# Pairwise dot products: one TensorE loop without peeled turns, first row group of 8 units, last 8 units stored whole, rows from GpSimd alone

### What is the reference?

```python
# x: (16384, 32, 128) float32
dot = jnp.einsum('bnd,bmd->bnm', x, x)
iu, ju = jnp.triu_indices(32, k=1)
flat = dot[:, iu, ju]          # (16384, 496)
```

### Which lines change?

TensorE runs one loop over all 32 turns; what was special in the first turn is done by semaphores that are raised ahead (`copied` by the four slots, `second_loaded` with each whole load). The first load and the last come in two parts of one unit each. `packed` is flat, so that a group can have another width. The first group has 8 units, 15 groups of 16 follow, and the last 8 units are stored whole. All 496 row stores are issued by GpSimd; the sync engine issues loads and whole stores.

```diff
--- before.py
+++ after.py
@@ -27,21 +27,20 @@
 LOAD_RING = 4
 RING = LOAD_RING * UNITS_PER_LOAD
 TURNS = UNITS // RING
-LAST_PARTS = 2
 SLOTS = 4
-FIRST_PARTS = 4
 COPIERS = 2
 
 UNITS_PER_GROUP = 16
-GROUPS = UNITS // UNITS_PER_GROUP
+FIRST_UNITS = 8
+WHOLE_UNITS = 8
 PACKS = 2
-TURN = PACKS * UNITS_PER_GROUP
+GROUP_TURN = PACKS * UNITS_PER_GROUP
+GROUP_TURNS = (UNITS - FIRST_UNITS - UNITS_PER_GROUP - WHOLE_UNITS) // GROUP_TURN
 TILES_PER_GROUP = UNITS_PER_GROUP * TILES_PER_UNIT
-GROUP_SIZE = PAIRS * SAMPLES_PER_TILE * TILES_PER_GROUP
-WHOLE_UNITS = 5
+FIRST_TILES = FIRST_UNITS * TILES_PER_UNIT
 WHOLE_TILES = WHOLE_UNITS * TILES_PER_UNIT
-LAST_TILES = TILES_PER_GROUP - WHOLE_TILES
+TILE_SIZE = PAIRS * SAMPLES_PER_TILE
 OUT_SIZE = PAIRS * (BATCH - WHOLE_TILES * SAMPLES_PER_TILE)
 
 
@@ -59,168 +58,153 @@
             return ctx.enter_context(nc.semaphore(name))
 
         x = ctx.enter_context(nc.sbuf_tensor("x", [DIM, RING, UNIT_COLS], fp32))
-        packed = ctx.enter_context(nc.sbuf_tensor("packed", [PARTITIONS, PACKS, ABOVE, TILES_PER_GROUP], fp32))
+        packed = ctx.enter_context(nc.sbuf_tensor("packed", [PARTITIONS, PACKS, ABOVE * TILES_PER_GROUP], fp32))
         whole = ctx.enter_context(nc.sbuf_tensor("whole", [PARTITIONS, WHOLE_UNITS, ABOVE, TILES_PER_UNIT], fp32))
         gram = ctx.enter_context(nc.psum_tensor("gram", [PARTITIONS, SLOTS, UNIT_DOTS], fp32))
 
         x_loaded = [sem(f"x_loaded{b}") for b in range(LOAD_RING)]
-        first_loaded = [sem(f"first_loaded{n}") for n in range(FIRST_PARTS + 1)]
-        last_loaded = [sem(f"last_loaded{n}") for n in range(1 + LAST_PARTS)]
+        second_loaded = {b: sem(f"second_loaded{b}") for b in (0, LOAD_RING - 1)}
         dots_ready = sem("dots_ready")
 
         copied = [sem("dve_copied"), sem("act_copied")]
         stored = [sem(f"stored{b}") for b in range(PACKS)]
-        sp_stored = sem("sp_stored")
         whole_stored = [sem(f"whole_stored{n}") for n in range(WHOLE_UNITS)]
 
         block = ctx.enter_context(nc.Block())
...
         @block.tensor
         def _(pe):
-            products(pe, 0, True, False)
-            with pe.Fori(1, TURNS - 1) as turn:
-                products(pe, turn, False, False)
-            products(pe, TURNS - 1, False, True)
...
+            with pe.Fori(0, TURNS) as turn:
+                for b in range(RING):
+                    load, unit = divmod(b, UNITS_PER_LOAD)
+                    if unit == 0:
+                        pe.wait_ge(x_loaded[load], turn * 16 + 16)
+                    elif load in second_loaded:
+                        pe.wait_ge(second_loaded[load], turn * 16 + 16)
+                    for n in range(COPIERS):
+                        pe.wait_ge(copied[n], turn * RING + b + 1)
+                    for t in range(TILES_PER_UNIT):
+                        for half in range(TILE_COLS // PAIR_COLS):
+                            cols = slice(t * TILE_COLS + half * PAIR_COLS, t * TILE_COLS + (half + 1) * PAIR_COLS)
+                            own = gram[half * PAIR_COLS:(half + 1) * PAIR_COLS, b % SLOTS, t * PAIR_COLS:(t + 1) * PAIR_COLS]
+                            last = nc.tensor.matmul(
+                                own.rearrange("p (m j) -> p m j", j=FEATS)[:, :, 1:],
+                                x[:, b, cols],
+                                x[:, b, cols].rearrange("p (m j) -> p m j", j=FEATS)[:, :, 1:],
+                                start=True, stop=True)
+                    last.then_inc(dots_ready, 1)
+        def in_group(buffer, tiles, rows, n):
+            group = packed[rows, buffer, 0:ABOVE * tiles].rearrange("p (j t) -> p j t", t=tiles)
+            return group[:, :, n * TILES_PER_UNIT:(n + 1) * TILES_PER_UNIT]
+        def copy_unit(copy, own, unit, slot, place):
+            for s in range(2 * own, 2 * own + 2):
+                rows = slice(s * FEATS, (s + 1) * FEATS)
+                source = gram[rows, slot, :].rearrange("p (t m j) -> p m j t", m=2, j=FEATS)[:, s % 2, 1:, :]
+                done = copy(place(rows), source)
+            done.then_inc(copied[own], 1)
+        def copy_group(eng, copy, own, before, buffer):
+            for n in range(UNITS_PER_GROUP):
+                eng.wait_ge(dots_ready, before + n + 1)
+                copy_unit(copy, own, before + n, n % SLOTS,
+                          lambda rows: in_group(buffer, TILES_PER_GROUP, rows, n))
+        def copy_all(eng, copy, own):
+            eng.sem_inc(copied[own], SLOTS)
+            for k in range(FIRST_UNITS):
+                eng.wait_ge(dots_ready, k + 1)
+                copy_unit(copy, own, k, k % SLOTS, lambda rows: in_group(1, FIRST_TILES, rows, k))
+            copy_group(eng, copy, own, FIRST_UNITS, 0)
+            eng.wait_ge(stored[1], ROWS * 16)
+            copy_group(eng, copy, own, FIRST_UNITS + UNITS_PER_GROUP, 1)
+            with eng.Fori(1, GROUP_TURNS) as turn:
+                eng.wait_ge(stored[0], turn * ROWS * 16)
+                copy_group(eng, copy, own, turn * GROUP_TURN + FIRST_UNITS, 0)
+                eng.wait_ge(stored[1], turn * ROWS * 16 + ROWS * 16)
+                copy_group(eng, copy, own, turn * GROUP_TURN + FIRST_UNITS + UNITS_PER_GROUP, 1)
+            eng.wait_ge(stored[0], GROUP_TURNS * ROWS * 16)
+            copy_group(eng, copy, own, UNITS - WHOLE_UNITS - UNITS_PER_GROUP, 0)
+            for n in range(WHOLE_UNITS):
+                eng.wait_ge(dots_ready, UNITS - WHOLE_UNITS + n + 1)
+                copy_unit(copy, own, UNITS - WHOLE_UNITS + n, n % SLOTS, lambda rows: whole[rows, n, :, :])
 
         @block.vector
         def _(dve):
-            copy_units(dve, nc.vector.tensor_copy, 0, 0, True, False)
-            with dve.Fori(1, UNITS // TURN - 1) as turn:
-                copy_units(dve, nc.vector.tensor_copy, 0, turn, False, False)
-            copy_units(dve, nc.vector.tensor_copy, 0, UNITS // TURN - 1, False, True)
+            copy_all(dve, nc.vector.tensor_copy, 0)
 
         @block.scalar
         def _(act):
-            copy_units(act, nc.scalar.copy, 1, 0, True, False)
-            with act.Fori(1, UNITS // TURN - 1) as turn:
-                copy_units(act, nc.scalar.copy, 1, turn, False, False)
-            copy_units(act, nc.scalar.copy, 1, UNITS // TURN - 1, False, True)
...
+            copy_all(act, nc.scalar.copy, 1)
 
         def wait_copied(eng, units):
 
             for n in range(COPIERS):
-                eng.wait_ge(copied[n], units)
-        LAST, LAST_BUFFER = GROUPS - 1, (GROUPS - 1) % PACKS
-        SPREAD_ROWS = sorted(range(ROWS), key=lambda i: (i % 4, i))
-        SP_ROWS = [i for i in SPREAD_ROWS if i % 5 < 3]
-        POOL_ROWS = [i for i in SPREAD_ROWS if i % 5 >= 3]
-        def loaded(b):
-            return x[:, b * UNITS_PER_LOAD:(b + 1) * UNITS_PER_LOAD, :].rearrange("p u c -> p (u c)")
+                eng.wait_ge(copied[n], units + SLOTS)
 
         @block.sync
         def _(sp):
-            for n in range(FIRST_PARTS):
-                part = slice(n * UNIT_COLS // FIRST_PARTS, (n + 1) * UNIT_COLS // FIRST_PARTS)
-                sp.dma_start(x[:, 0, part], x_t[0, :, part]).then_inc(first_loaded[n], 16)
-            sp.dma_start(x[:, 1, :], x_t[0, :, UNIT_COLS:]).then_inc(first_loaded[FIRST_PARTS], 16)
+            def load(b, n):
+                sp.dma_start(x[:, b * UNITS_PER_LOAD:(b + 1) * UNITS_PER_LOAD, :].rearrange("p u c -> p (u c)"),
+                             x_t[n]).then_inc(x_loaded[b], 16)
+                if b in second_loaded:
+                    sp.sem_inc(second_loaded[b], 16)
+            def load_parts(b, n):
+                sp.dma_start(x[:, b * UNITS_PER_LOAD, :], x_t[n, :, 0:UNIT_COLS]).then_inc(x_loaded[b], 16)
+                sp.dma_start(x[:, b * UNITS_PER_LOAD + 1, :], x_t[n, :, UNIT_COLS:]).then_inc(second_loaded[b], 16)
+            load_parts(0, 0)
             for b in range(1, LOAD_RING):
-                sp.dma_start(loaded(b), x_t[b]).then_inc(x_loaded[b], 16)
+                load(b, b)
             with sp.Fori(1, TURNS - 1) as turn:
                 for b in range(LOAD_RING):
                     sp.wait_ge(dots_ready, (turn - 1) * RING + (b + 1) * UNITS_PER_LOAD)
-                    sp.dma_start(loaded(b), x_t[turn * LOAD_RING + b]).then_inc(x_loaded[b], 16)
-            for b in range(LOAD_RING - 1):
+                    load(b, turn * LOAD_RING + b)
+            for b in range(LOAD_RING):
                 sp.wait_ge(dots_ready, (TURNS - 2) * RING + (b + 1) * UNITS_PER_LOAD)
-                sp.dma_start(loaded(b), x_t[LOADS - LOAD_RING + b]).then_inc(x_loaded[b], 16)
-            sp.wait_ge(dots_ready, UNITS - RING)
-            sp.dma_start(x[:, RING - 2, :], x_t[LOADS - 1, :, 0:UNIT_COLS]).then_inc(last_loaded[0], 16)
-            for n in range(LAST_PARTS):
-                part = slice(n * UNIT_COLS // LAST_PARTS, (n + 1) * UNIT_COLS // LAST_PARTS)
```

(45 more changed lines are left out.)

### Where does the old version spend its time?

One profiled execution on the slowest core, in us unless ns is written; L12 is line 12 of the kernel. 1 busy time (PEld: TensorE's weight loads), 2 busy tenths in 40 slices (PEclk: granted clock), 3 DMA queues, 4 the chain that ended last, 5 costly groups with the idle time before them and its releaser, 6 DMA issues.

```text
span 734.9 us, 36814 instructions
## 1 busy us (share of the span) xinstructions
PE 534.6 (73%) x16384; PEld 519.9 (71%) x16384; DVE 340.3 (46%) x512; ACT 290.2 (39%) x513; POOL 270.9 (37%) x481
## 2 busy tenths in 40 slices
PE   4878777777768777787767667767777776767782
PEld 4878777676767776686767667767777776767682
DVE  1446435454544445454444444544544445445542
ACT  1345424343443434344344334434433334334442
POOL 0006263170721808145180451806235063360821
PEclk8899999999999999999999999999999999999997
DMA  9999999999999999999999999999999999999994
GB/s 350 429 387 372 427 427 425 431 425 427 426 428 427 425 428 427 427 425 426 427 428 424 429 425 425 406 422 425 427 429 423 421 418 418 400 423 405 423 362 131
DMA packets 37006, 301.89 MB, mean 411 GB/s; under 512 B 15932, under 2 KB 17912, under 8 KB 19164
## 3 DMA queue, kind: packets, MB, share of 16 engines
q1 hardware_dynamic: 21356, 270.60, 87.7%
q0 software_dynamic: 15632, 31.04, 11.1%
HBM read 268.44 MB, written 33.14 MB: 410 GB/s over the span
## 4 chain that ended last, share of the span: by engine, by line
DMA 71%; PE 21%; issue 4%; SPq 1%; POOL 0%; DVE 0%; ACT 0%; POOLq 0%; DVEq 0%; ACTq 0%
DMA x<-x_t 67%; PE gram L108 21%; DMA dots<-packed 4%; POOL dots L161 0%; SPq L189 0%; SPq L182 0%; DVE packed L138 0%; ACT packed L138 0%; POOLq L161 0%; DVEq L57 0%; DVE whole L138 0%; SPq L183 0%; ACTq L134 0%; POOLq L167 0%
## 5 line engine op out<-in xcount | busy, mean ns | idle before, releaser
L108 PE MATMUL gram<-x 128*64 128x62 f32 x16384 | 534.6, 230 | 186.9 <-DMA x<-x_t 171.4
L108 PEld LDWEIGHTS gram<-x 128*64 128x64 f32 x16384 | 519.9, 145 | 201.6 <-DMA x<-x_t 93.3
L138 DVE COPY packed<-gram 32x496 f32<-32x496 f32 x502 | 333.6, 665 | 378.1 <-PE gram L108 352.2
L138 ACT COPY packed<-gram 32x496 f32<-32x496 f32 x502 | 283.3, 564 | 426.0 <-PE gram L108 399.9
L161 POOL DMA_DIRECT2D dots<-packed x465 | 263.2, 566 | 435.3 <-DVE packed L138 418.1
L162 POOL DMA_DIRECT2D dots<-packed x12 | 7.6, 635 | 13.0 <-DVE packed L138 13.0
L138 DVE COPY whole<-gram 32x496 f32<-32x496 f32 x10 | 6.6, 664 | 4.6 <-PE gram L108 4.6
L138 ACT COPY whole<-gram 32x496 f32<-32x496 f32 x10 | 5.6, 564 | 5.6 <-PE gram L108 5.6
L138 ACT ACT_TABLE_LOAD x1 | 1.3, 1283 | 0.9 <-PEq L232 0.9
L232 POOL MEMSET const-float32-0.0<- 128x1 f32 x1 | 0.1, 99 | 0.4 <-issue 0.4
L232 POOL MEMSET const-bfloat16-1.0<- 128x1 bf16 x1 | 0.1, 102 | 0.0
## 6 DMA issues: line engine op xcount, KB each, us to landing
x<-x_t SPq DMA_DIRECT2D x126, 2048.0 KB, 17.9
x<-x_t SPq DMA_DIRECT2D x2, 1024.0 KB, 11.3
dots<-packed POOLq DMA_DIRECT2D x15, 124.0 KB, 6.1
dots<-packed POOLq DMA_DIRECT2D x15, 120.0 KB, 10.8
dots<-packed POOLq DMA_DIRECT2D x15, 116.0 KB, 15.3
dots<-packed POOLq DMA_DIRECT2D x15, 112.0 KB, 20.3
dots<-packed POOLq DMA_DIRECT2D x15, 108.0 KB, 6.8
dots<-packed POOLq DMA_DIRECT2D x15, 104.0 KB, 12.0
```

Source lines behind the costliest of these rows:

```text
L108: last = nc.tensor.matmul(own.rearrange("p (m j) -> p m j", j=FEATS)[:, :, 1:], x[:, b, cols], x[:, b, cols].rearrange("p (m j) -> p m j", ...
L138: done = copy(place(rows, k, last), source)
```

### How long did it take before?

| | before |
|---|---|
| median of 3 runs | 735.1 us |
| the profiled execution: its own time / its span | 736.83 us / 734.9 us |
| PE busy / DVE busy / ACT busy | 534.6 / 340.3 / 290.2 us |
| moved by DMA | 301.89 MB, mean 411 GB/s |
| share of 16 DMA engines: hardware queue q1 / software queue q0 | 87.7% / 11.1% |

### What was expected?

The prediction took the whole run as bound by the DMA engines, with the gain at the end, behind the sync engine's row stores: 735.1 - 8.8 + 1.2 + 0.9 + 0.5 = 728.9 us, between 725.5 and 733.5.

### What happened to the run time?

The kernel needs nearly the same time, 0.25% less.

The changed kernel takes 733.37 us (median of 20 runs, 731.97 to 733.83); the kernel before, run beside it, 734.78 us (20 runs, 732.48 to 736.35). The ratio is 0.9975, 95% interval 0.9963 to 0.9987: faster by a quarter of a per cent, 1.4 us. The forecast was 728.9 us, 0.84% faster.

The account below looks back on a forecast made before the run.

Parts of the forecast that it names:

- 2.6 us of costs: Set against the 8.8 us saved at the end: 1.2 us TensorE matmuls, 0.9 us extra bytes, 0.5 us shared engines.
- Ahead of the change the end was the sync engine: End: 19 row stores take 17.61 us to issue, so whole stores land at 734.9, 12.0 us behind the last copy.
- After the change the end comes 3.2 us behind the last copy: End: sync engine has only whole stores left; the last follows its copy by 0.5 + 2.7 us, saving 8.8 us.
- The last unit loaded in one piece: End: TensorE does 64 matmuls behind the last load instead of 32, about 1.2 us more.
- 0.37 MB more: End: three more units stored whole write 0.37 MB more, 0.9 us at 425 GB/s.
- the sharing of the engines: End: row stores now share the DMA engines with the last loads, estimated at another 0.5 us.
- The opening moves by well under a microsecond: Opening: a shorter first group and one PE body move it by well under a microsecond.
- the middle stays: Middle: loop over turns, ring of four loads and copies stay, so it stays as is, some 425 GB/s.
- The way to the other side: End: last rows still land 27.4 us after issue at 720, ending at 747; not expected; 0.06 for slower overall.
- its own timetable: End: GpSimd issues the last group's 31 rows from about 702.3, 17.5 us at 0.57 each, until 720.

### Why the forecast of 728.9 us was wrong

The forecast: the sync engine's row stores no longer delay the last whole stores, which saves 8.8 us at the end; 2.6 us of costs; 728.9 us in all, 0.84% faster. Measured were 733.4 us and 0.25% (0.13 to 0.37%).

**The main cause: GpSimd's DRAIN at the end of the block became the end of the run.** It is an instruction that the kernel doesn't write; it follows GpSimd's last wait, and the run ends when it is over. In the changed kernel the last row landed at 719.7 us, the sync engine had seen all its stores land at 722.4, and the drain ran from 719.9 to 730.1, with idle DMA engines from 722.4 on. With twelve early row stores cut in halves, GpSimd's last pause of some 3 us fell 27 DMAs ahead of its end instead of 120; at the end that shortened only the drain (2.6 us instead of 10.2; the last row landed at 719.8), and the kernel took 725.6 us, 7.8 us less than the changed kernel. With GpSimd's waits ahead of the drain moved to the sync engine, so that the drain overlaps with the rows' landing, it took 728.0 us.

Step by step:

- *Ahead of the change the end was the sync engine, 19 rows for 17.6 us and the whole stores behind them.* Right: its last wait ended at 734.4 of 734.9 us. But a second path was nearly as long and wasn't looked at: GpSimd's drain, 8.65 us, over at 732.5. So a sync engine that finishes sooner could bring some 2 us at most, unless GpSimd, too, finished sooner.
- *After the change the end comes 3.2 us behind the last copy instead of 12.0, 8.8 us less.* This is the step that failed: it took the sync engine's path for the whole end and put GpSimd's drain at nothing. Measured were 13.0 us. The sync engine's own path did shrink, to 5.1 us behind the last copy; it is 1.9 us longer than the forecast 3.2 because the last four whole stores landed one after another, 0.66 us apart, from 720.4 to 722.4. But the rows, now all on GpSimd, landed last at 719.7, and 10.2 us of drain came behind them.
- *The last unit loaded in one piece costs 1.2 us, 0.37 MB more cost 0.9 us, the sharing of the engines 0.5 us.* They were worked out for a last load that lands later. It landed at 713.6 instead of 720.4, and TensorE's last 64 matmuls began when it and ScalarE's copy, 0.1 us later, were both there. The first term didn't set the time: with the old loop and loads and the change's groups, the last unit came in two parts, the last copy ended 1.3 us later, and the span ended at 730.4 us instead of 730.3. The other two weren't measured by themselves; they can reach the time only by way of the last row's landing.
- *The opening moves by well under a microsecond, the middle stays.* Wrong for the opening: a side effect of some 2 us in the medians. In its profile the kernel before lost some 3.5 us of DMA time between 25 and 100 us (403 and 406 GB/s against 422 and 427). Parts of the change were run on the kernel before, each against it: the first unit loaded in one part took 733.4 us, 2.2 us less; the TensorE loop with all the new loads, that one included, 733.2, 2.4 less, so nothing is shown for the loop by itself; the groups with all rows on GpSimd, without loop and loads, 733.6, 1.9 less. The last two have no edit in common, and still they don't add up: the whole change brings 1.4. The intervals of all of them overlap.
- *The way to the other side, rows that land 27.4 us after issue and end at 747.* It didn't happen: the last row was issued at 711.8, not at 720, and landed 7.9 us later, 6.1 us behind the last load.

That the time came out at 733.4 and not later was luck: the forecast missed a cost and a gain. An estimate by its own timetable, with no lead in the opening: rows issued until 720, a last row that lands 4.6 us later (as GpSimd's last did in the kernel before) to 7.9 us later (as in the changed kernel), and a drain of 10.2 us end the span at 735 to 738 us, against 734.9 before. By this estimate the changed kernel is ahead only because of the lead, which the forecast didn't have.

A reading of why the gains don't add up, argued from the profiles and not isolated: the lead over the kernel before reaches the end only through what stands there. With the TensorE loop and loads alone the 248th of the 256 units was copied 5.6 us sooner, but the sync engine took 21.2 us instead of 17.6 to issue its 19 rows. With the groups alone and with the whole change GpSimd starts to issue the last group's rows at 695.4 and 694.9, the last of them lands at 719.8 and 719.7, and the drain takes 10.2 us in both.

What stays open: why a shorter first group brings as much lead as the TensorE loop and loads do. ScalarE's waits for rows to be stored, before it copies into their buffer, fell from 22.9 us in total to 5.3 with the groups alone, to 9.1 with the whole change and to 6.4 with the TensorE loop and loads alone, but stayed at 22.9 with the first unit loaded in one part, which gained as well. With the twelve early stores cut in halves they were 27.6 us, and still the 248th unit was copied at 694.6, as in the changed kernel (694.5). So neither these waits nor TensorE's stalls in the opening, which the groups alone left in place, are the one cause. What GpSimd does in its drain isn't shown either; shown is that its length goes with the DMAs issued since GpSimd's last pause.

### What carries over to other kernels?

Before work is moved off the engine that ends last, find when every other engine is through with the end of the block, the closing DRAIN included: the second-latest path, here some 2 us ahead of the last (732.5 against 734.4), bounds the gain. Look at the line of the block's end, not only at the chain of waits, which stopped at the last copy and named no drain. When GpSimd issues many DMAs, have its last one land early, or let its last waits be done by another engine, so that the drain overlaps with something (5.3 us less here), or count its DMAs, so that one of its pauses comes shortly ahead of the last (7.8 us less here).

### What did the runs show of the hardware that wasn't expected?

- GpSimd's DRAIN behind landed DMAs of its own took 8.648 us in four kernels (101 DMAs since its last pause of about 3 us), 10.200 us in two (120) and 2.605 us in one (27): 0.40 us and 0.0817 us for each DMA, by the first two; the third then comes out at 2.60. The sync engine's DRAIN took 7 to 13 ns, TensorE's 0.55 to 0.79 us. The Trainium skill, "VectorE: DVE Perf Modes", section "The DRAIN you can't avoid", says of the boilerplate DRAINs of preamble and postamble that they take about 12 ns on all five engines. The sync engine's is of that size; GpSimd's is 217 to 850 times that. These stand on the kernel's own `nc.Block()` line, and no run shows whether they are the DRAINs that the page means; for this place the measurement decides.
- In these traces GpSimd pauses between two DMAs, the first time ahead of its 129th. With 477 or 496 DMAs the pauses are of 3.02 us and 124 DMAs apart (129th, 253rd, 377th); with twelve DMAs cut in halves the second came 105 DMAs behind the first, then 124 again, and they took 2.58, 3.02, 3.02 and 2.52 us. The Trainium skill, "DMA: Bandwidth & Descriptors", section "SWDGE vs HWDGE vs iDMA", says that GpSimd computes the descriptors of its DMAs in software and writes them to rings. That pause and drain are housekeeping of such rings would fit; no run here shows it.
- Issuing a row store on the sync engine took 0.93 to 0.94 us when the rows began at 707 to 712 us, and 1.12 us in two kernels in which they began at 695 and 706 us (21.4 and 21.2 us for 19). In all of them loads were still moving on the same queue at first, so that alone doesn't tell them apart; the cause isn't shown.
- A drain recorded from ahead of GpSimd's last issue was longer, 16.8 us, but ended 5.1 us behind the last landing instead of 10.4 us.
